# Looking up a row per edge: block digits added inside the matmul and a maximum read from PSUM, in place of a mask, a product and a sum

### What is the reference?

```
h = (x_flat @ W_gat).reshape(M, 4 heads, 4 experts)
a_src, a_dst = (h * att_src).sum(-1), (h * att_dst).sum(-1)
e = leaky_relu(a_src[src] + a_dst[dst], 0.2)
ee = exp(e - e_max[dst])                      # the kernel takes an upper bound m_dst for e_max
denom = segment_sum(ee, dst);  agg = segment_sum(h[src] * ee / denom[dst], dst)
scores = layernorm(agg + b).mean(over heads)  # top 2 of 4 experts, softmax
for ei in range(4): out += g[ei] * (gelu(x @ W1[ei] + b1[ei]) @ W2[ei] + b2[ei])
```

### What was edited?

The table is cut differently: 112 rows and 28 blocks, in place of 125 rows and 25 blocks. Twelve more rows are put under the 112: the block number of an edge is written with two digits in base 6, and each of the twelve rows holds, for its value of its digit, 0 in the blocks that have this digit and -2^100 in the others. The left operand of the lookup is a one-hot of the row and of both digits at once (124 rows), so that the matmul adds -2^100 or twice that to every block but the right one. VectorE then takes the maximum over the 28 blocks straight from PSUM. The block mask, the product and its tile fall away. To lay the table out anew, the target values are stored to DRAM and loaded again before the loop, into a cleared tile, and the mask is added. Each supertile's row numbers now come in three transfers (row, tens digit, units digit) in place of one. The digits and the mask are worked out in an earlier stage.

```diff
+LP, LB, LOW = 112, 28, 6
+LR = LP + 2 * LOW
+BIG = 2.0 ** 100
...
-        self.gpart = nc.dram_tensor("gpart", (GSUP, SUP * 128), F32, kind="Internal").ap()
+        self.gpart = nc.dram_tensor("gpart", (3, GSUP, SUP * 128), F32, kind="Internal").ap()
...
+        def block_mask(do):
+            dve = do.eng
+            high_row, low_row, tens, units, differs = mask_work[:, 0:1], mask_work[:, 1:2], *(
+                mask_work[:, 2 + n * LB:2 + (n + 1) * LB] for n in range(3))
+            block = c.iota[:, 0:LB]
+            do(dve.tensor_scalar(high_row, c.row[:, :], float(LP), None, ALU.is_ge))
+            do(dve.tensor_scalar(low_row, c.row[:, :], float(LP + LOW), None, ALU.is_ge))
+            do(dve.scalar_tensor_tensor(out=c.digit[:, :], in0=high_row, scalar=-float(LP), in1=c.row[:, :], op0=ALU.mult, op1=ALU.add))
+            do(dve.scalar_tensor_tensor(out=c.digit[:, :], in0=low_row, scalar=-float(LOW), in1=c.digit[:, :], op0=ALU.mult,
+                                        op1=ALU.add))
+            do(dve.tensor_tensor(high_row, high_row, low_row, ALU.subtract))
+            do(dve.tensor_scalar(tens, block, float(LOW), None, ALU.is_ge))
+            for n in range(2, -(-LB // LOW)):
+                do(dve.scalar_tensor_tensor(out=tens, in0=block, scalar=float(n * LOW), in1=tens, op0=ALU.is_ge, op1=ALU.add))
+            do(dve.scalar_tensor_tensor(out=units, in0=tens, scalar=-float(LOW), in1=block, op0=ALU.mult, op1=ALU.add))
+            do(dve.tensor_scalar(differs, tens, c.digit[:, 0:1], high_row, ALU.not_equal, ALU.mult))
+            do(dve.tensor_scalar(units, units, c.digit[:, 0:1], low_row, ALU.not_equal, ALU.mult))
+            do(dve.tensor_tensor(units, units, differs, ALU.add))
+            do(dve.tensor_scalar(c.off_block[:, :], units, -BIG, None, ALU.mult))
...
-                for out, made_here in ((c.gpart, at_row[:, 1, :]), (c.gnum[:, 0, :], block_of[:, 0, :]), (c.gnum[:, 1, :], at_row[:, 0, :]),
+                for out, made_here in ((c.gpart[0], at_row[:, 1, :]), (c.gpart[1], node[:, 1, :]), (c.gpart[2], block_of[:, 1, :]), (c.gnum[:, 0, :], block_of[:, 0, :]), (c.gnum[:, 1, :], at_row[:, 0, :]),
...
-                    yield from divide(block_of, at_row, node, TP)
+                    yield from divide(block_of[:, 0, :], at_row[:, 0, :], node[:, 0, :], TP)
+                    yield from divide(block_of[:, 1, :], at_row[:, 1, :], node[:, 1, :], LP)
+                    yield from divide(node[:, 1, :], block_of[:, 1, :], block_of[:, 1, :], LOW)
...
-        d_hi, d_lo = sb("d_hi", [TP, NT * 2 * GH], F32R), sb("d_lo", [TP, NT * 2 * GH], F32R)
+        d_hi, d_lo = sb("d_hi", [128, LB * 2 * GH], F32R), sb("d_lo", [128, LB * 2 * GH], F32R)
+        table = sb("table", [128, LB, 2 * GH])
...
-        def turn_rows(dve, n, j):
-            dve.tensor_scalar(turned_hot[0:TP, j % 2, :], part_in[0:TP, j % 2, :], c.row[0:TP, :], None,
+        def turn_rows(dve, j):
+            dve.tensor_scalar(turned_hot[0:LR, j % 2, :], part_in[0:LR, j % 2, :], c.digit[0:LR, :], None,
                               ALU.is_equal).then_inc(s["turned_ready"], 1)
-            c.fence(dve)
-            dve.tensor_tensor(at_block[:, j, :, :], bc(c.iota[:, 0:NT], 1, SUP),
-                              bc(lo[:, bass.ds(n * SUP, SUP)], 2, NT), ALU.is_equal).then_inc(s["block_ready"], 1)
+        PART_ROWS = ((0, LP), (LP, LP + LOW), (LP + LOW, LR))
...
+                dve.memset(table[:, :, :], 0.0).then_inc(cleared, 1)
                 for n in range(2):
-                    dve.wait_ge(s[f"part_in{n}"], 16)
-                    turn_rows(dve, n, n)
+                    dve.wait_ge(s[f"part_in{n}"], 48)
+                    turn_rows(dve, n)
...
-            STEPS_E = 3
+            STEPS_E = 2
...
-                dve.wait_ge(s[f"part_in{j % 2}"], 16 * (k * (ROW_SLOTS // 2) + j // 2 + 1))
+                dve.wait_ge(s[f"part_in{j % 2}"], 48 * (k * (ROW_SLOTS // 2) + j // 2 + 1))
                 dve.wait_ge(s["looked_up"], n + 1)
-                turn_rows(dve, n, j)
+                turn_rows(dve, j)
 
             def pick(k, j):
 
                 n = k * ROW_SLOTS + j
                 dve.wait_ge(s["looked_up"], n + 1 + 2)
-                dve.wait_ge(s["block_ready"], n + 1)
-                dve.tensor_tensor(chosen_rows, found[:, :, 0:NT * 2 * GH].rearrange("p q (c t) -> p q c t", t=NT),
-                                  bc(at_block[:, j, :, :], 2, 2 * GH), ALU.mult).then_inc(s["picked"], 1)
+                dve.tensor_reduce(picked[:, j % 2, :, :], found[:, :, 0:LB * 2 * GH].rearrange("p q (c t) -> p q c t", t=LB), AX.X,
+                                  ALU.max).then_inc(s["picked"], 1)
+                x, above, below = w[:, j % 2, :, :], picked[:, j % 2, :, 0:GH], picked[:, j % 2, :, GH:2 * GH]
                 dve.wait_ge(s["picked"], n + 1)
-                dve.tensor_reduce(picked[:, j % 2, :, :], chosen_rows, AX.X, ALU.add).then_inc(s["e_steps"], 1)
-                x, above, below = w[:, j % 2, :, :], picked[:, j % 2, :, 0:GH], picked[:, j % 2, :, GH:2 * GH]
-                dve.wait_ge(s["e_steps"], n * STEPS_E + 1)
                 dve.wait_ge(w_in[j], (k + 1) * 16 * SUP)
                 dve.tensor_tensor(x, S[:, j, :, 0:GH], above, ALU.add).then_inc(s["e_steps"], 1)
                 dve.scalar_tensor_tensor(out=below, in0=S[:, j, :, 0:GH], scalar=0.2, in1=below, op0=ALU.mult,
                                          op1=ALU.add).then_inc(s["e_steps"], 1)
-                dve.wait_ge(s["e_steps"], n * STEPS_E + 3)
+                dve.wait_ge(s["e_steps"], n * STEPS_E + 2)
                 dve.tensor_tensor(x, x, below, ALU.max).then_inc(s["e_ready"], 1)
...
-            by_column = rows_d[:, :, :].rearrange("p t c -> p c t")
-            high_part, low_part = (a[:, :].rearrange("p (c t) -> p c t", t=NT) for a in (d_hi, d_lo))
+            by_column = table[:, :, :].rearrange("p t c -> p c t")
+            high_part, low_part = (a[:, :].rearrange("p (c t) -> p c t", t=LB) for a in (d_hi, d_lo))
             cut = Chain(dve, s["cut"])
             own_edges(dve)
             cut(dve.tensor_tensor(x4[:, :, :], a_dst, m_dst, ALU.subtract))
             cut(dve.scalar_tensor_tensor(out=m_dst, in0=a_dst, scalar=0.2, in1=m_dst, op0=ALU.mult, op1=ALU.subtract))
             cut(dve.tensor_copy(a_dst, x4[:, :, :]))
+            dve.wait_ge(table_in, 32)
+            cut(dve.tensor_tensor(by_column, by_column, bc(c.off_block[:, :], 1, 2 * GH), ALU.add))
             cut(dve.tensor_copy(high_part, by_column))
             cut(dve.tensor_tensor(low_part, by_column, high_part.bitcast(F32), ALU.subtract))
             pick(0, 0)
...
-                c.fence(sp)
-                sp.dma_start(part_in[:, j, :], c.gpart[bass.ds(n, 1), :].broadcast_to([128, SUP * 128])).then_inc(
-                    s[f"part_in{j}"], 16)
+                for kind, (a, b) in enumerate(PART_ROWS):
+                    c.fence(sp)
+                    sp.dma_start(part_in[a:b, j, :], c.gpart[kind, bass.ds(n, 1), :].broadcast_to([b - a, SUP * 128])).then_inc(
+                        s[f"part_in{j}"], 16)
...
+            sp.wait_ge(s["cut"], 3)
+            for a, b in ROWS:
+                sp.dma_start(gdst_v[a:b], rows_d[a:b, :, :]).then_inc(table_out, 16)
+            sp.wait_ge(table_out, 32)
+            sp.wait_ge(cleared, 1)
+            whole = LP * (LB - 1)
+            sp.dma_start(table[0:LP, 0:LB - 1, :], c.gdst[0:whole].rearrange("(t p) d -> p t d", p=LP)).then_inc(table_in, 16)
+            sp.dma_start(table[0:NODES - whole, LB - 1, :], c.gdst[whole:NODES]).then_inc(table_in, 16)
...
-                    out = found[:, q, 0:NT * 2 * GH]
-                    hot = turned_hot[0:TP, j, q * 128:(q + 1) * 128]
-                    pe.matmul(out, hot, d_hi[:, :], start=True, stop=False)
-                    last = pe.matmul(out, hot, d_lo[:, :], start=False, stop=True)
+                    out = found[:, q, 0:LB * 2 * GH]
+                    hot = turned_hot[0:LR, j, q * 128:(q + 1) * 128]
+                    pe.matmul(out, hot, d_hi[0:LR, :], start=True, stop=False)
+                    last = pe.matmul(out, hot, d_lo[0:LR, :], start=False, stop=True)
                 last.then_inc(s["looked_up"], 1)
...
-            pe.wait_ge(s["cut"], 5)
+            pe.wait_ge(s["cut"], 6)
```

More of the change, by code:

```diff
@@ L92, in __init__ @@
         self.eps = self.sb("eps", [128, 1])
+        self.digit, self.off_block = self.sb("digit", [128, 1]), self.sb("off_block", [128, LB])
         self.ready = nc.alloc_semaphore("constants_ready")
@@ L621, in stage_relations @@
         idx = sb("idx", [128, SUPS, SUP], I32)
+        mask_work = sb("mask_work", [128, 2 + 3 * LB])
         free = c.big[:, KB * AGGW:]
@@ L771, in dve_pass @@
                     do(dve.tensor_scalar(wide_iota[:, part * 128:(part + 1) * 128], c.iota[:, :], float(part * 128), None, ALU.add))
+                block_mask(do)
             def aside(dve, w, g, h, sup):
@@ L1265, in _ @@
```

(19 more changed lines are left out.)

### Where does the old version spend its time?

One profiled execution on the slowest core, in us unless ns is written; L12 is line 12 of the kernel. 1 busy time (PEld: TensorE's weight loads), 2 busy tenths in 40 slices (PEclk: granted clock), 3 DMA queues, 4 the chain that ended last, 5 costly groups with the idle time before them and its releaser, 6 DMA issues. The chain is left out here.

```text
span 4319.5 us, 87939 instructions
## 1 busy us (share of the span) xinstructions
PE 3816.7 (88%) x23837; PEld 3425.8 (79%) x23837; DVE 2969.2 (69%) x6838; ACT 2032.4 (47%) x4760; POOL 2145.5 (50%) x2102
## 2 busy tenths in 40 slices
PE   7899999999999997998999677777767689999996
PEld 6799999999999986897888666666667578888885
DVE  7799999999999987656333223323232379999997
ACT  3566666666666654676222100000000268888884
POOL 0355555555555530100000677777777167777772
PEclk9999999999999997999999556666665589999997
DMA  4455555656555540001544333333333223232325
GB/s 133 147 177 177 176 177 175 179 176 177 177 175 177 176 133 18 13 19 54 169 149 150 112 105 105 104 104 105 104 105 106 61 53 82 66 77 69 73 51 129
DMA packets 226997, 509.07 MB, mean 118 GB/s; under 512 B 51805, under 2 KB 94299, under 8 KB 220426
## 3 DMA queue, kind: packets, MB, share of 16 engines
q0 software_dynamic: 116736, 313.66, 25.3%
q1 hardware_dynamic: 106389, 187.30, 14.9%
q10 hardware_dynamic: 3679, 5.79, 0.4%
HBM read 434.08 MB, written 72.49 MB: 117 GB/s over the span
## 5 line engine op out<-in xcount | busy, mean ns | idle before, releaser
L685 POOL DMA_INDIRECT big<-table,e_idx x784 | 746.9, 953 | 883.6 <-DVE e_idx L721 645.0
L356 POOL DMA_INDIRECT big<-table,e_idx x784 | 766.7, 978 | 819.8 <-DVE e_idx L460 353.7
L703 PE MATMUL psum<-e_near_hot,big 128*128 128x64 f32 x3136 | 600.7, 372 | 282.3 <-issue 201.0
L703 PEld LDWEIGHTS psum<-e_near_hot,big 128*128 128x128 f32 x3136 | 578.2, 283 | 315.3 <-issue 241.4
L2191 POOL DMA_INDIRECT g_S<-gsrc,g_idx x512 | 613.9, 1199 | 193.3 <-issue 159.1
L468 DVE TENSOR_TENSOR big<-psum,big 128x512 f32<-128x512 f32 x784 | 539.7, 688 | 36.5 <-PE psum L375 22.6
L435 ACT ACTIVATE e_hT_hi<-psum 128x256 fp32r<-128x256 f32 x784 | 301.2, 384 | 551.5 <-PE psum L375 551.5
L748 DVE TENSOR_TENSOR big<-big,psum 128x128 f32 x196 | 56.6, 289 | 662.7 <-PE psum L703 547.0
L386 PE MATMUL psum<-e_w_hi,e_hT_hi 128*128 128x256 f32 x1568 | 507.1, 323 | 0.3 <-ACT psum L420 0.3
L386 PE MATMUL psum<-e_w_hi,e_hT_lo 128*128 128x256 f32 x1568 | 442.4, 282 | 0.0
L386 PE MATMUL psum<-e_w_lo,e_hT_hi 128*128 128x256 f32 x1568 | 438.3, 280 | 0.0
(11 more groups left out here) (405 smaller groups left out, 8989.5 us busy)
## 6 DMA issues: line engine op xcount, KB each, us to landing
big<-in_attr_t SPq DMA_DIRECT2D x392, 128.0 KB
g_rest<-gpart SPq DMA_DIRECT2D x128, 256.0 KB, 3.2
big<-table,e_idx POOLq DMA_INDIRECT x1568, 3.3
table<-C SPq DMA_DIRECT2D x26, 896.0 KB
table<-n_rows SPq DMA_DIRECT2D x24, 896.0 KB
experts<-g_region SPq DMA_DIRECT2D x15, 560.0 KB
g_S<-gsrc,g_idx POOLq DMA_INDIRECT x512
table<-big SPq DMA_DIRECT2D x25, 224.0 KB
```

The costliest lines, as they stand in the source:

```text
L356: pool.indirect_dma_start(G[:, j % 2, q, :], None, table, bass.IndirectOffsetOnAxis(idx[:, j, q:q + 1], 0)).then_inc(s[f"G_in{j % 2}{q}"], 16)
L685: pool.indirect_dma_start(G[:, j % n, q, :], None, c.table1, bass.IndirectOffsetOnAxis(idx[:, j, q:q + 1], 0)).then_inc(s[f"G_in{j % n}"], 16)
L703: last = pe.matmul(acc[:, b, :], G[:, j % n, q, b * 128:(b + 1) * 128], onehot[:, q, :], start=q == 0 and (b == 0 or s is sems[1]), stop=q ...
```

### How fast was the old version?

| | |
|---|---|
| median of three runs | 4320.53 us (4318.65 to 4325.95) |
| the profiled execution | 4321.28 us, span 4319.5 us |
| TensorE busy over the span | 88% |
| VectorE busy over the span | 69% |
| ScalarE busy over the span | 47% |
| GpSimd busy over the span | 50% |
| last stage, share of VectorE, TensorE, ScalarE, GpSimd busy from 3600 to 3800 us | 96%, 96%, 85%, 79% |
| granted TensorE clock there | 1.00 of full |

### What happened to the run time?

New time over old: 1.0034, so close to no change.

The changed kernel takes 4336.7 us (median of nine runs, 4332.1 to 4339.91), against 4321.36 us before (nine runs beside them, 4317.71 to 4325.95). The ratio is 1.0034, with a 95% interval of 1.0023 to 1.0044: a third of a per cent slower, about 15 us. The profiled execution of the changed kernel took 4330.32 us (span 4328.5 us), the fastest of its runs, so its trace shows somewhat less than the typical loss.

The account below looks back on a forecast made before the run. GpSimd's gathers, held up by VectorE's spread write, were to bound the loop at about 6.25 us per supertile: 24 us more over about 120 supertiles, plus some 5 us before the loop, giving 4348 us, range 4285 to 4405 us.

Parts of the forecast that it names:

- VectorE's saving: Last stage: product and block mask go, reduction grows; about 1.05 us less per supertile, VectorE alone allowing some 5.0 us.
- TensorE's own limit: Last stage: TensorE's lookups grow from 200 to 224 columns; its own limit is 5.6 to 5.8 us per supertile.
- GpSimd as the third limit: Last stage: four gathers take 5.0 us, each spread write adds 0.9 to 2.16 us; period between 5.9 and 7.1 us.
- The size: Whole kernel: 4348 us, from 24 us more in the loop and some 5 us before it.
- the phase: Where spread writes fall among gathers: near best at 6.06 us before, then set by gather latency, about 6.25 us on average.
- The sign: Whole kernel: slower by over 0.2%, chance 0.55; faster by over 0.2% 0.33; within 0.2% 0.12.
- The kernel before: Last stage before the change: 6.06 us per supertile, VectorE the one others wait for, VectorE and GpSimd near the best phase.
- The delay ahead of the loop: Before the loop: the table's trip through DRAM, the digits and the mask add some 5 us.

Follow-up runs that it names:

- run 6: No label, but part of "a run 6 us faster than the median": the changed kernel's profiled execution, 4330.32 us.

### Why was the prediction right?

**The cause, stated outright.** The change saves VectorE about 1.05 us in each of 128 supertiles, and none of it reaches the end of the kernel, because four indirect gathers, made by GpSimd, take 6.1 us per supertile with one of them held up by VectorE's 2.16 us spread write. The change even lengthens the hold: by the traces the gathers keep GpSimd busy for 629.2 us where it was 613.9. VectorE now waits for them, 141.3 us in 62 waits. Three changes to the kernel show it. With one gather in place of four the changed kernel took 4279.9 us and the kernel before 4310.1 us, so the saving is real and worth 30 us once the gathers are light (TensorE, at 5.69 us per supertile, is then the next limit). With the spread write cut into two instructions of 1.16 us, one of them moved ahead of the maximum, and the arithmetic unaltered, the changed kernel took 4292.4 us in place of 4336.7. With 1.08 us of useless VectorE work added per supertile it took 4320.9 us, 16 us less than without.

**VectorE's saving.** The forecast took out a product of 0.98 us and 0.16 us of block mask, and let the reduction grow from 0.99 to 1.1 us. The new maximum over 896 numbers in PSUM measured 1.08 us. Two spreads with no wait between them lie 5.05 us apart, where 5.0 us was forecast for VectorE alone. Right.

**TensorE's own limit.** Forecast at 5.6 to 5.8 us per supertile; with one gather in four the loop ran at 5.69 us and TensorE was busy for 99%. The columns of a lookup, 224 in place of 200, cost nothing that shows: a lookup's matmuls took 327 and 275 ns in the mean, 325 and 274 ns before. (The forecast read 5.8 us of TensorE's busy time per supertile; its row gives 0.969 x 6.06 = 5.87 us. Nothing hangs on that.) Right.

**GpSimd as the third limit.** The forecast read three rows of the kernel before: a gather takes 0.94 us, 0.30 us lie between two, and one that began inside a spread write took 2.06 us and ended 0.8 us after it. From that it gave GpSimd a period of 5.0 us plus 0.9 to 2.16 us, by the phase at which the write falls. Measured loops were 6.12 us with the change, 6.07 before, and 5.96 with the maximum taken twice, which is near the floor of 5.9. The hold itself measured 0.81 to 1.95 us in the changed kernel's trace, a little under the forecast's 0.9 to 2.16, since a gather that begins less than 0.04 us inside the write still passes. That the cause is the write itself was only read from the timeline then; the write in two halves shows it. The time for which gathers are held fell from 1.18 to 0.51 us per supertile with the same numbers written. That it is the making of descriptors that waits, as the forecast read it, no trace shows. The Trainium skill, page "SBUF — State Buffer", section "SBUF: two separate sides", has a rule that bears on this: VectorE and GpSimd share one pair of ports, held as an exclusive lock for a whole instruction, and a VectorE instruction with two inputs in SBUF takes it only against a GpSimd instruction that reads SBUF. This trace agrees: the spread write has two inputs in SBUF, the gather reads its row numbers there (`g_idx`), and gathers that begin inside the write take 2.16 to 2.25 us in place of 0.95. Right.

**The size.** 4348 us was forecast, 27 us more than before; 4336.7 was measured, 15 us more. The term that was too large is the phase, the moment at which the spread write falls among the gathers: 6.25 us per supertile was expected, 6.12 came, so that the loop's part was put at 24 us and is 5.6 us in the trace (a run 6 us faster than the median). The forecast let VectorE wait before every supertile and so meet the gathers always at one phase. The trace mostly shows pairs instead: one interval of 7.0 to 7.6 us with a wait of about 2.4 us, and then one of about 5.0 us without, in which a buffer that came ready meanwhile is used up. Two spreads hold up two of eight gathers, by about 2.3 us in all, and 8 x 1.25 + 2.3 = 12.3 us for two gives the 6.1. The sign was in part luck. The held time per supertile was 1.10 us before and 1.18 us with the change, and 0.97 us with 1.08 us of work put back: it hangs on a phase that the forecast could bound but not work out, and by an estimate from these runs 0.12 us less of it in each of the 128 supertiles would have made up the whole 15 us.

**The kernel before was not quite where it was put.** The forecast called VectorE the pace at 6.06 us, with GpSimd level with it. With one gather in four the old kernel ran at 5.97 us and 12 us faster. About 0.1 us per supertile of what looked like VectorE's own work was loss to the gathers.

**The delay ahead of the loop.** Forecast at 5 us for the new table's trip through DRAM and its mask; from the first gather to the first spread it was 6.2 us more (39.3 against 33.1). Without the trip the kernel took 4332.6 us, 4 us less, and was still 0.22% slower than before (0.12 to 0.31%). How much of the 15 us is start and how much is loop stays open within a few microseconds. By the traces the start grew by 6.2 us and the loop by 5.6; profiles of nearly the same loop gave 6.12 and 6.16 us per supertile; and by the medians some 11 of the 15 us are still there without the trip.

### What carries over to other kernels?

Before taking work from an engine that is 96% busy, look at the engines that wait for nothing: here GpSimd, busy for 79%, with a fixed 0.3 us before each gather and 1.5 us of waiting in 400, was as full as VectorE. Here the short wait list, and not the high busy share, gave the pace away. Where GpSimd issues indirect transfers beside VectorE, the length of the longest VectorE instruction is a cost of its own: cut it into pieces shorter than the step between two transfers, with other work between them, before shortening VectorE's total. On the kernel before, without the change, this was not tried.

### What did the runs show of the hardware that was not expected?

- Adding work can pay. With a 1.08 us reduction from PSUM added to each supertile the kernel was 16 us faster, and it stretched no gather: of the 129 that began inside a reduction none took more than 1.0 us.
- A one-operand write of 1,920 f32 numbers from SBUF to SBUF took 1.16 us, where the two-operand product took 2.16, and it held gathers up as well, even 62 that were already running when it began. The two-operand product let every gather pass that was already running, 110 in the changed kernel and 119 in the kernel before. The same section of the Trainium skill says that GpSimd cannot write the descriptors of a transfer while VectorE runs in a two-port performance mode. The length of 1.16 us, about half, fits such a mode, and the gathers held though already running fit it too; the trace doesn't name the mode.
- The hold works both ways. VectorE's one-hot write of 512 numbers took 487 ns in the mean with one gather per supertile, when no gather ran beside it, and 565 ns with four. In the loop with four, the 113 writes in which a gather ended took 551 ns in the median, and the 7 that lay wholly inside a gather 484 ns in the mean:

```profile
L2243 DVE TENSOR_SCALAR g_turned_hot<-g_rest,digit 124x512 fp32r<-124x512 f32 x68 | 33.1, 487 | 1.2
```

```profile
L2243 DVE TENSOR_SCALAR g_turned_hot<-g_rest,digit 124x512 fp32r<-124x512 f32 x64 | 36.1, 565 | 1.0
```

The first is the changed kernel with one gather, the second the changed kernel, both from 3700 to 4100 us.
- By the section "A bandwidth-pool intuition that's wrong (but worth ruling out)" of that page, a transfer that a VectorE copy blocks ends about 115 ns after VectorE's instruction. The one-operand write agrees for gathers that were already running: they end 0.12 us after it (3795.86 + 1.38 = 3797.24 us against 3795.96 + 1.16 = 3797.12 us). A gather that begins inside a write, of either kind, ends about 0.8 us after it (in the changed kernel 3803.96 + 2.23 = 3806.19 us against 3803.21 + 2.16 = 3805.37 us): most of its 0.94 us of work is still to be done when it is let go, and there the measurement decides.
